# One clock-keeping product instead of two ahead of the turn of the maxima, in layers 2 and 3

## What was changed

The default number of products of zeros in `pe_TM` of layers 2 and 3 goes from 2 to 1. Steps 0, 1 and 8 keep their own numbers, and layer 1 keeps its 2. So the 13 other steps lose one product of 128x128 by 128x512 bf16 each. The products write zeros into psT, which the transpose that follows overwrites; no other instruction changes.

```diff
             wait(pe, s_mb, m)
             wait(pe, s_kh if L1 else s_kl, made_tk[0])
-            c.pe_keep_clock(psT[:], 2 if L1 else {0: 5, 1: 3, 8: 5}.get(m, 2))
+            c.pe_keep_clock(psT[:], 2 if L1 else {0: 5, 1: 3, 8: 5}.get(m, 1))
             wait(pe, s_mx, (m + 1) * ND)
             nc.tensor.transpose(psT[:, 0:P], mxp[:], c.ident[:]).then_inc(s_mt, 1)
```

## What the kernel has to compute

```python
x = x + _L2_xattn_ref(_layernorm(x), ctx, pos, pos, Wq, Wkv, Wout, bout)   # 32 heads of 8
x = x + _L2_ffn_ref(_layernorm(x), weight, w_scale, bias)                  # int8 product
x = x + _L3_xattn_ref(_layernorm(x), ctx, pos, pos, Wq, Wkv, Wout, bout)
...
q = apply_axial_rope((x @ Wq).reshape(b, n, 32, 8), pos)
k = apply_axial_rope(k, pos)
logits = jnp.einsum('bqhd,bkhd->bhqk', q, k) * scale
w = jax.nn.softmax(logits, axis=-1)
attn = jnp.einsum('bhqk,bkhd->bqhd', w, v)
return attn.reshape(b, n, 256) @ Wout + bout
```

## Baseline

| | |
|---|---|
| time, median of 3 | 348.17 us (346.84 to 348.42) |
| profiled execution | 349.22 us, span 347.4 us |
| spans of the cores | core 6: 347.4 us; the seven others 343.3 to 344.6 us |
| mean granted clock | core 6: 0.985; the seven others 0.995 to 1.000 |
| TensorE matmul busy | 310.8 us (89%), 2488 instructions |
| VectorE busy | 258.5 us (74%) |
| products of zeros into psT | 47, 379 ns each (median) |

### Profiler output for the unedited kernel

One profiled execution on the slowest core, in us unless ns is written; L12 is line 12 of the kernel. 1 busy time (PEld: TensorE's weight loads), 2 busy tenths in 40 slices (PEclk: granted clock), 3 DMA queues, 4 the chain that ended last, 5 costly groups with the idle time before them and its releaser, 6 DMA issues. The chain is left out here.

```text
span 347.4 us, 7074 instructions; the slowest of 8 cores (343.3 to 347.4 us)
## 1 busy us (share of the span) xinstructions
PE 310.8 (89%) x2488; PEld 247.3 (71%) x2488; DVE 258.5 (74%) x568; ACT 176.1 (51%) x390; POOL 174.2 (50%) x177
## 2 busy tenths in 40 slices
PE   6898799988979988989898989789987999899994
PEld 2576699986769746749798888546654666479994
DVE  3668788894599589975499995666688667469986
ACT  1565677652463648627766534125452356445631
POOL 1199805280353569110434975489824750166850
PEclk9899999999899999999999999999999899999999
DMA  7859701555000092016164000370000000360000
GB/s 186 246 177 242 172 3 52 222 123 158 2 0 3 1 307 117 3 49 226 27 226 156 4 2 0 111 299 2 3 3 0 0 2 2 126 231 10 1 2 30
DMA packets 12094, 30.60 MB, mean 88 GB/s; under 512 B 4118, under 2 KB 7963, under 8 KB 10140
## 3 DMA queue, kind: packets, MB, share of 16 engines
q1 hardware_dynamic: 12060, 30.16, 27.5%
HBM read 29.89 MB, written 0.26 MB: 87 GB/s over the span
## 5 line engine op out<-in xcount | busy, mean ns | idle before, releaser
L129 DVE TENSOR_TENSOR moe_wl<-moe_raw,moe_wh 128x768 fp32r<-128x768 f32 x39 | 42.8, 1105 | 8.0 <-ACT moe_wh L121 8.0
L121 ACT CAST moe_wh<-moe_raw 128x768 fp32r<-128x768 f32 x47 | 39.1, 839 | 6.4 <-PE L1moe_psY L2468 6.4
L2394 POOL TENSOR_TENSOR L1moe_hl<-L1moe_hf,L1moe_hh 128x256 fp32r<-128x256 f32 (+1 forms) x24 | 20.3, 844 | 30.8 <-ACT L1moe_hh L2771 30.3
L1527 ACT ACTIVATE L_pT<-L_psE 128x1024 f32<-128x1024 f32 x20 | 20.5, 1024 | 27.6 <-PE L_psE L1491 27.6
L1506 DVE TENSOR_REDUCE L_mxp<-L_psS 128x8 f32<-128x1024 f32 (+2 forms) x24 | 24.6, 1039 | 6.3 <-PE L_psS L1482 6.1
L547 POOL TENSOR_TENSOR moe_wl<-moe_raw,moe_wh 128x1024 fp32r<-128x1024 f32 x9 | 21.5, 2384 | 10.9 <-ACT moe_wh L537 10.3
L2452 PE MATMUL L1moe_psGU<-L1in_xh,moe_wh 128*128 128x256 f32 (+1 forms) x96 | 20.0, 290 | 4.2 <-issue 2.7
L537 POOL CAST moe_wh<-moe_raw 128x1024 fp32r<-128x1024 f32 x9 | 11.8, 1314 | 19.7 <-PE l_psY L704 19.7
L129 POOL TENSOR_TENSOR moe_wl<-moe_raw,moe_wh 128x768 fp32r<-128x768 f32 x10 | 18.5, 1846 | 2.8 <-DVE L3moe_hl L2394 2.5
L2452 PE MATMUL L1moe_psGU<-L1in_xh,moe_wl 128*128 128x256 f32 (+1 forms) x96 | 19.1, 280 | 0.0
L2452 PE MATMUL L1moe_psGU<-L1in_xl,moe_wh 128*128 128x256 f32 (+1 forms) x96 | 18.9, 280 | 0.0
(11 more groups left out here) (485 smaller groups left out, 1048.7 us busy)
## 6 DMA issues: line engine op xcount, KB each, us to landing
moe_raw<-in_L_pack SPq DMA_DIRECT2D x15, 1152.0 KB, 7.1
moe_raw<-in_L_attn SPq DMA_DIRECT2D x12, 512.0 KB, 6.0
moe_raw<-in_L_pack SPq DMA_DIRECT2D x2, 768.0 KB, 5.5
x<-in_x SPq DMA_DIRECT2D x1, 256.0 KB, 3.2
w_L1q<-in_L_xattn_Wq SPq DMA_DIRECT2D x1, 256.0 KB
w_L1d<-in_L_xattn_Wkv_dca SPq DMA_DIRECT2D x1, 256.0 KB
w_L1o<-in_L_xattn_Wo SPq DMA_DIRECT2D x1, 256.0 KB
w_L2q<-in_L_xattn_Wq SPq DMA_DIRECT2D x1, 256.0 KB
```

Of the source, the lines that this page charges most:

```text
L121: copy(self.c.wh[:, s], self.c.raw[:, s]).then_inc(self.s_hi, 1)
L129: ops.tensor_tensor(self.c.wl[:, s], self.c.raw[:, s], self.c.wh[:, s].bitcast(F32), ALU.subtract).then_inc(self.s_lo, 1)
L1527: nc.scalar.activation(pT[m % 2][:], psE[:], ACT.Exp, scale=SCALE).then_inc(s_ex, 1)
L2394: ops.tensor_tensor(hl[u % SETS][ch][0:rows, :], hf[m % NB][0:rows, :], hh[u % SETS][ch][0:rows, :].bitcast(F32), ALU.subtract).then_inc(s ...
```

## A guess before measuring

The loop between TensorE and VectorE was taken to bound each inner attention step; 5 x 0.22 = 1.1 us, counted as 0.9, was the gain, with clock falls against it. Most likely 347.3 us, range 345.8 to 350.2.

## Timing with the edit

The kernel now needs 0.61% more time.

| | before | after |
|---|---|---|
| time, median of 6 executions each | 348.58 us | 350.65 us |
| ratio, 95% interval | | 1.0061 (1.0033 to 1.0088) |
| profiled execution, span | 349.22 us, 347.4 us | 350.72 us, 348.9 us |
| cores with a stretch at half clock between 240 and 290 us | 2 (cores 4, 6) | 5 (cores 1, 2, 4, 5, 6; 6 twice) |
| sum of these stretches over the 8 cores | 6.8 us | 30.7 us |

The time went up by 0.6%. Its length is worked out from the granted clock (PEclk) of windows of 1 us, as the sum of 2 x (1 - PEclk) us.

What follows compares the result with a forecast made beforehand.

Steps and rivals of the forecast that it cites:

- At most 5 of the 13 products lie on the path.: Attentions of layers 2 and 3: in 5 of 16 turns the weight load did not wait for the maxima.
- 5 x 0.22 = 1.1 us, of which I count 0.9.: Gain on TensorE ahead of the turns: 0.22 us per product on the path, cut since steps may change kind.
- The steady steps stay over 80% busy, so I expect no new fall in them; the thin place, just ahead of step 9, gets slightly thinner.: TensorE's clock in the attention: no new fall in steady steps; before, 1.53 of 2.00 us busy ahead of a fall.
- One such fall costs the metric some 3 us.: Core 6's clock fall around 270 us: it ended at 347.4 us, the others at 343.3 to 344.6.
- The longer idle times before the turns make the clock fall on more cores or a second time: Strongest opposite case, ahead of the turns: 3.5 us per fall, about 351 us; slower by over 0.5%: 0.22.

Runs made afterwards that it cites:

- the ready steps thinned: One product of zeros instead of two in steps 3, 6, 9, 10 and 15 alone, against the kernel before; 349.66 us, ratio 1.0035.
- the waiting steps thinned: One product of zeros instead of two in steps 2, 4, 5, 7, 11, 12, 13 and 14; alone, against the kernel before, 347.78 us, ratio 0.9991.

## Looking back

### Why the prediction was wrong

The prediction was 347.3 us (345.8 to 350.2), most likely within 0.5%; measured were 350.65 us and a ratio of 1.0061, and 1.0067 in a second measurement. The time lies outside the range, and it went up where a small gain was forecast.

**The main cause.** TensorE's granted clock stays at half for longer, and on more cores. It falls from full to half (2.4 to 1.2 GHz) just behind the passage from layer 2 to layer 3, around 264 to 270 us, in both kernels on some cores. Counted over the profiles of all kernels made, of the falls that began between 264 and 272 us 13 of 15 were over after 3.4 us where steps 9 and 10 had two products or more, and only 3 of 24 where they had one or none; the others lasted 6.8 us or longer. In the profile before, the 8 cores spent 6.8 us at half clock in this attention, after it 30.7 us. The cores with a mean clock under 0.9865 went from 0.25 per execution (4 in 16, measured later) to 3.2 (16 in 5). Since the metric is the slowest of 8 cores, such a core sets it: in all 5 executions after, the slowest core had a mean clock of 0.980, about 14 us at half, and 0.980 to 0.985 in 4 more; in 29 executions before it had 0.980 once and 0.985 to 1.000 in the others.

With the second product put back in steps 9 and 10 alone, and the eleven others left at one, the ratio to before was 0.9984 (0.9965 to 1.0004). In that sitting the four cores of one die were held at 0.81 of full clock in other stages; on the four others the slowest core ended at 345.6 us on average, against 346.1 before. With the product put back in steps 3, 6 and 15 instead, the loss stayed: 1.0059 (1.0019 to 1.0099).

What a fall costs differs. In the stretch from the first turn to the last projection a single fall of 3.4 us cost a core 0.7 to 1.0 us in 20 of 25 cases and 0.1 to 0.2 in five; one of 6.8 us cost 1.2 to 1.8 us where it began between 264 and 268 us, and 2.6 where it began at 274. The slowest core of the profile after, core 6, had one of 3.4 us at 254 us and one of 6.8 at 277.9, took 3.5 us longer for the attention than the cores without a fall, and ended at 348.9 us; the latter ended at 342.3 to 344.4. So what made this one core slowest was not a fall at steps 9 and 10. In a second profile of the change the slowest core, at 347.7 us, had three falls of 3.4 us and none longer (it began the attention late, at 229.1 us), and the next, at 346.7 us, had one of 6.8 at 267.7. The link from the falls at steps 9 and 10 to the time thus rests on the executions with the product put back, not on these two profiles.

**"At most 5 of the 13 products lie on the path."** Right: in steps 3, 6, 9, 10 and 15 the turn came 0.20 to 0.23 us sooner after the maxima, in the eight others it moved against them by 0.03 at most (cores without a fall). The run with one product in the eight others alone had cores without a fall at 68.03 to 68.07 us, against 68.02 to 68.08 before.

**"5 x 0.22 = 1.1 us, of which I count 0.9."** Over-sized by half: cores without a fall gained 0.43 us (68.05 to 67.62 us from the first turn to the last projection). Steps 3 and 15 kept their 0.21 us. That of step 6 was waited away in step 7, where VectorE, busy with the layer's output and its norm, sets the start of the maxima (247.52 before, 247.50 after on core 7, though the turn of step 6 came at 245.89 and 245.66). That of step 9 was gone by 268.51 us, where TensorE stood at the same time in both traces, and that of step 10 by the turn of step 11 (274.46 us in both). What absorbed the latter can be seen. VectorE's addition for the queries of the last item on core 7, before and after:

```profile
272.16 0.99 DVE L1218 TENSOR_TENSOR L_qr<-L_t 128x256 f32<-128x256 f32 x1
273.18 1.22 DVE L1506 TENSOR_REDUCE L_mxp<-L_psS 128x8 f32<-128x1024 f32 x1
```

```profile
271.94 1.20 DVE L1218 TENSOR_TENSOR L_qr<-L_t 128x256 f32<-128x256 f32 x1
273.18 1.22 DVE L1506 TENSOR_REDUCE L_mxp<-L_psS 128x8 f32<-128x1024 f32 x1
```

It began 0.22 us sooner and ended at the same 273.15 us. GpSimd's row of that time had not moved, here before and after:

```profile
271.83 1.04 POOL L1347 TENSOR_TENSOR L_kbl<-L_kl,mask 128x512 fp32r<-128x512 f32 x1
```

```profile
271.82 1.04 POOL L1347 TENSOR_TENSOR L_kbl<-L_kl,mask 128x512 fp32r<-128x512 f32 x1
```

On core 2 after, whose fall had put it behind GpSimd's work, nothing of GpSimd ran beside the same addition, and it took 0.42 us:

```profile
275.48 0.42 DVE L1218 TENSOR_TENSOR L_qr<-L_t 128x256 f32<-128x256 f32 x1
```

Where it began 0.11, 0.33 or 0.55 us after GpSimd's masking product of 1.04 us (one, two and three products of zeros in step 10), it took 1.21, 0.99 and 0.77 us. So each time it ended 0.28 us behind that product, and what TensorE gained was waited away. The Trainium skill, "SBUF — State Buffer", section "Who interferes with whom", says that a VectorE instruction with two inputs in SBUF and a GpSimd instruction that reads SBUF contend. These rows agree with it.

**"The steady steps stay over 80% busy, so I expect no new fall in them; the thin place, just ahead of step 9, gets slightly thinner."** This is the step that failed. The place was named rightly, and so was the core of the matter, that a core's fall decides the slowest core; what it would do was not. The chances rested on the idea that a product less only makes a new fall a little likelier. The runs show that the products in this place do a second thing: with two of them in steps 9 and 10, 13 of 15 falls were over after 3.4 us, with one or none 3 of 24. And steps 9 and 10 were both among the five that were counted as pure gain. Nor did the steps behind the passage stay over 80% busy. TensorE on core 7, which had no fall, in steps 10 and 11 before and after:

```profile
270.00:276.00 6.00, 5.04 (x67) 3.35 (x64) 4.22 (x9) 1.63 (x4) 4.92 (x6) 1.00 0.01 3
```

```profile
270.00:276.00 6.00, 4.60 (x64) 3.15 (x62) 4.45 (x9) 1.63 (x4) 4.92 (x6) 1.00 0.01 3
```

That is 84% before and 77% after, and it is in step 11, at 274.3 and 277.9 us, that two cores had new falls of 6.8 us after the change.

**"One such fall costs the metric some 3 us."** Mis-sized. The fall of core 6 before cost it 0.2 us: it took 68.23 us for the attention, the cores without a fall 68.05. The rest of its delay was there before, since it began the attention at 229.0 us and the others at 225.0 to 226.2, after falls of its own near 10 and 88 us.

**"The longer idle times before the turns make the clock fall on more cores or a second time", "about 351 us", at 0.22 for a loss of over 0.5%.** The time came out there, and more cores fell. That the number fits is partly luck, as the reason given was not the one shown: with the product taken out only in the eight steps whose turns wait, the time was 0.9991 (0.9969 to 1.0013) of before.

**What stays open.** With steps 9 and 10 alone thinned the ratio was 1.0015 (0.9985 to 1.0044), and with the ready steps thinned 1.0035 (1.0006 to 1.0064), against 1.0061 and 1.0067 for all thirteen; the intervals overlap, so how the loss adds up over the steps isn't settled. Steps 9 and 10 are shown to be needed for it, in the one sitting in which they were put back, and not shown to be enough. Nor is it settled what makes a fall begin: before, core 5 had TensorE busy for 1.06 and 1.55 us of the two windows from 264 to 268 us and no fall, core 4 for 0.86 and 1.78 us and a fall. How often one begins also changed: with steps 3, 6 and 15 thinned, alone or with 9 and 10, 7 of 8 cores fell between 264 and 271 us, with the waiting steps thinned as well only 2 or 3 of 8. The falls at 274 and 278 us (cores 1 and 6, and one core of the second profile of the change) came in the two profiles of the change and in no other; each began just behind the turn of step 11, which had waited 0.61 us for the maxima instead of 0.39. As the same wait without a fall there stands in the profiles with only some of the thirteen thinned, their own cause is open.

### What to carry to other kernels

A product that only keeps the clock should be judged by where the granted clock falls and how long it stays down, on all cores, and not by whether its engine time lies on the path. Here the same products were both: the five whose removal shortened the path included the two that held the falls short. Such products are to be cut one group at a time, and the falls counted over cores and executions, since a profile of one execution has too few of them to decide. Here no cut was faster beyond its interval; the best, all but steps 9 and 10, came to 0.9984 (0.9965 to 1.0004).

### What the runs showed of the hardware

- Falls in this stretch had lengths of 3.4, 6.8, 10.2 and once 23.9 us, and no other. In windows of this stretch without a change of the clock it was 0.50 or 1.00. The Trainium skill, "TensorE: Matmul & The Clock Gate", section "What's actually happening", gives just these two states for the gate, and the trace agrees.
- In one sitting the four cores of die 0 stood at a third value for some 15 us in the routed experts of layer 3, in both kernels profiled there. Two windows of core 0 with steps 9 and 10 thinned:

```profile
320.00:322.00 2.00, 2.00 (x17) 2.00 (x17) 1.76 (x4) 1.18 (x3) 1.64 (x2) 0.81 0.00 0
322.00:324.00 2.00, 2.00 (x17) 2.00 (x17) 1.48 (x5) 1.50 (x3) 1.43 (x2) 0.81 0.01 4
```

  Cores 4 to 7 stayed at 1.00 there. The same page of the Trainium skill, section "Seeing it yourself", tells of a limiter that takes a whole die to 13/16 of full speed (0.81) once three of its cores run dense products. The value and the whole die agree with it; that three busy cores bring it on doesn't show here, since die 1 ran the same program at full clock.
- An addition of 128x256 on VectorE with both inputs in SBUF took 0.42 us alone and 0.77 to 1.21 us beside a masking product of GpSimd.
- Adding a product of zeros in each of thirteen steps cost every core without a fall 0.8 us, and removing one gave 0.4: with three, the turns of steps 4, 5, 12 and 14 no longer waited for the maxima either, and with one, the gains of steps 6 and 9 or 10 met other waits.
